# Gathering a layer's expert rows in the next layer, and pacing its scatters

## The edit

The second layer's scatters are no longer issued at once: one or two go behind each of the first 44 attention steps, each group after the step's scores have been read. The expert tiles start at step 46 instead of 24 and end at step 127. At the layer's end only the first four chunks are gathered. The other 28 chunks are gathered by GpSimd in the third layer, two chunks (four indirect DMAs) in each round at step 18, and VectorE adds a round's two chunks behind steps 1, 5, 8 and 9, one add each, before that sequence is read at step 11. The tables of positions and weights and the buffers of gathered rows now live across layers.

```diff
@@ layer1
-    A0, AL = 24, 82
-    C0, CL = A0 + AL + 3, 20
+    A0, AL = 46, 82
...
-            for i in range(TOP * CH):
-                scatter_pool(pool, q, xbuf, sent, i)
+            for n in range(A0 - 2):
+                if n >= 1:
+                    A.wait_taken(pool, n - 1)
+                for i in share(TOP * CH, A0 - 2, n):
+                    scatter_pool(pool, q, xbuf, sent, i)
             for i in range(WB):
                 s.ys_stored[i].wait(pool, 16 * (TILES // WB))
-            for c in range(CH):
-                gather_pool(pool, q, s, ybuf, gathered, c)
+            for c in range(GB):
+                gather_pool(pool, g, s, ybuf, g.back_landed, c)
...
-                ch.wait(max(kept[NC * of:NC * (of + 1)]) or 1)
...
-                for c in share(CH, CL, n - C0):
-                    experts_part(c)
-        s.next_layer()
@@ layer2
+ADDS = (1, 5, 8, 9)
...
+                        elif item == ("wide_k", 1):
+                            for c in range(NC * n + GB, min(NC * (n + 1) + GB, CH)):
+                                gather_pool(pool, g, s, ybuf, gathered, c)
...
+                def experts_part(i):
+
+                    n, k = batch(rd, "ahead"), i % TOP
+                    c = NC * n + i // TOP
+                    if c >= CH:
+                        return
+                    if k == 0:
+                        dve.wait_ge(gathered[c % GB], 16 * TOP * (c // GB + 1))
+                    else:
+                        dve.wait_ge(added, TOP * c + k)
+                    dve.scalar_tensor_tensor(out=g.x_all[:, c, :], in0=g.back[:, c % GB, k, :], scalar=g.mix[:, k, c:c + 1],
+                                             in1=g.x_all[:, c, :], op0=ALU.mult, op1=ALU.add).then_inc(added, 1)
+                    if k == TOP - 1:
+                        dve.wait_ge(added, TOP * (c + 1))
+                        dve.memset(st.pad[:, :], 0.0).then_inc(s.mixed.sem, 1)
...
                     for item in beside(rd, t):
                         do(item)
+                    if t in ADDS and "ahead" in KINDS[rd[0]]:
+                        experts_part(ADDS.index(t))
```

More of the change, by code:

```diff
@@ L719, in sorting_signals, with sorting_buffers @@
     return s
-def sorting_buffers(sb, CH, width):
+def sorting_buffers(g, sb, CH, width):
     q = Names()
@@ L741, in sorting_buffers @@
     q.rboth = sb("rboth", [P, CH])
-    q.mix = sb("mix", [P, TOP, CH])
+    q.mix = g.mix
     q.hot = sb("hot", [P, TOP, CH, E])
@@ L748, in sorting_buffers @@
     q.posf = sb("posf", [P, TOP, CH])
-    q.pos = sb("pos", [P, TOP, CH], U32)
+    q.pos = g.pos
     q.over = sb("over", [P, E, CH])
@@ L762, in sorting_buffers @@
     q.ys = sb("y_tile", [P, WB, D])
-    q.back = sb("back", [P, GB, TOP, D])
+    q.back = g.back
     return q
@@ L976, in sem @@
             return ctx.enter_context(nc.semaphore("l1_" + name))
-        q = sorting_buffers(sb, CH, 2 * HID + HC + D)
+        q = sorting_buffers(g, sb, CH, 2 * HID + HC + D)
         W_DOWN, W_BUP, W_BDOWN = HID, 2 * HID, 2 * HID + HC
@@ L1047, in layer1 @@
         sent = sem("sent")
-        gathered = [sem(f"gathered{i}") for i in range(GB)]
         rrow_ready = sem("rrow_ready")
@@ L1329, in take_y @@
                                   ALU.add).then_inc(s.ys_ready.sem, 1)
-            kept = [0] * CH
             def take_output(of):
@@ L1335, in take_output @@
                 x = g.x_all[:, of * NC:(of + 1) * NC, :]
-                ch.wait(max(kept[NC * of:NC * (of + 1)]) or 1)
                 C.took(dve.tensor_tensor(x, x, chunks(b[:, 0:S]), ALU.add), ("out", of))
                 C.wait_taken(dve, ("out", of))
[L1339 to L1351, removed]
+                dve.tensor_tensor(x, x, over_chunks(w["bout1"][:, :]), ALU.add)
             keys(("k", 0, 0))
@@ L1546, in wait_earlier, with layer2 @@
             eng.wait_ge(t, self.before(rd, i) + 1)
-def layer2(nc, g, B):
-    w = g.w
+def layer2(nc, g, B, ybuf):
+    w, s = g.w, g.sorting
+    CH, TILES = NC * B, sorted_tiles(NC * B * P)
     with ExitStack() as ctx:
@@ L1630, in layer2 @@
         ahead_chain = sem("ahead_chain")
+        gathered = g.back_landed
+        added = sem("added")
         qk_chain = [sem(f"qk_chain{l}") for l in range(DEPTH)]
@@ L2286, in sem @@
             return ctx.enter_context(nc.semaphore("l3_" + name))
-        q = sorting_buffers(sb, CH, 3 * HID)
+        q = sorting_buffers(g, sb, CH, 3 * HID)
         bq_one = sb("bq_one", [P, FB])
@@ L2716, in program @@
         hold(ctx, 0, SHARED)
+        g.pos = ctx.enter_context(nc.sbuf_tensor("pos", [P, TOP, NC * B], U32))
+        g.mix = ctx.enter_context(nc.sbuf_tensor("mix", [P, TOP, NC * B], FP32))
+        g.back = ctx.enter_context(nc.sbuf_tensor("back", [P, GB, TOP, D], FP32))
         g.x_all = ctx.enter_context(nc.sbuf_tensor("x_all", [P, NC * B + RC, D], FP32))
@@ L2734, in program @@
         g.written = ctx.enter_context(nc.semaphore("written"))
+        g.back_landed = [ctx.enter_context(nc.semaphore(f"back_landed{i}")) for i in range(GB)]
         n_loads = [0] * 4
@@ L2797, in program @@
         if 2 in PHASES:
-            layer2(nc, g, B)
+            layer2(nc, g, B, ybuf)
+            g.sorting.next_layer()
         if 3 in PHASES:
```

## What the kernel has to compute

```python
xn = _layernorm(x)
x = x + _L1_attn_ref(xn, ...) + _L1_ffn_ref(xn, ...)   # alibi attention, 16 heads; 8 experts, top 2
xn = _layernorm(x)
x = x + _L2_attn_ref(xn, ...) + _L2_ffn_ref(xn, ...)   # two-way forgetting attention; two local-attention blocks

def _L1_ffn_ref(x, gate_w, w1, b1, w2, b2):
    gate_probs = softmax(xf @ gate_w.T)
    topk_scores, topk_idx = top_k(gate_probs, 2)
    topk_scores = topk_scores / sum(topk_scores)
    h = relu(einsum('td,ehd->teh', xf, w1) + b1)
    expert_out = einsum('teh,edh->ted', h, w2) + b2
    out = einsum('ted,te->td', expert_out, combine)
```

## Where the time went without the edit

| | |
|---|---|
| median of 3 runs | 3242.56 us (3234.95 to 3244.84) |
| profiled execution: time, span | 3245.88 us, 3244.1 us |
| TensorE busy | 2763.1 us (85%) |
| VectorE busy | 2074.9 us (64%) |
| ScalarE busy | 1803.6 us (56%) |
| GpSimd busy | 865.7 us (27%) |
| mean granted TensorE clock | 0.921 |

### Its profile

The page is one execution under the profiler, slowest core; times in us unless marked ns, Lnnn a source line. Parts: engine busy times, 40 slices in busy tenths (PEclk is TensorE's granted clock), DMA queues, the critical chain, the costliest instruction groups (busy, mean ns, idle before and its releaser), DMA issues. The chain is left out here.

```text
span 3244.1 us, 67843 instructions
## 1 busy us (share of the span) xinstructions
PE 2763.1 (85%) x25934; PEld 2041.7 (63%) x25934; DVE 2074.9 (64%) x6115; ACT 1803.6 (56%) x3624; POOL 865.7 (27%) x877
## 2 busy tenths in 40 slices
PE   6862788888758899999999999999999756999965
PEld 5751466666435566666666666666666445899953
DVE  4541433333444676667776667776667457999998
ACT  1220344444214566667666666666666347888886
POOL 2226000000421222212222212222212135333377
PEclk8855899999769999999999999999999867999987
DMA  6111134443110000000000000000000001666611
GB/s 185 27 20 47 39 117 126 124 124 123 36 47 6 11 5 8 12 12 12 12 2 12 12 12 12 12 2 12 12 12 12 6 13 47 200 200 201 198 48 46
DMA packets 104320, 175.12 MB, mean 54 GB/s; under 512 B 16417, under 2 KB 73281, under 8 KB 103873
## 3 DMA queue, kind: packets, MB, share of 16 engines
q1 hardware_dynamic: 95808, 153.98, 16.0%
q0 software_dynamic: 8192, 16.79, 1.8%
HBM read 131.00 MB, written 26.74 MB: 49 GB/s over the span
## 5 line engine op out<-in xcount | busy, mean ns | idle before, releaser
L266 DVE TENSOR_REDUCE l_tops<-bank 128x2 f32<-128x256 f32 (+1 forms) x384 | 196.7, 512 | 284.5 <-PE bank L247 167.7
L1948 POOL TENSOR_TENSOR l_rinv<-l_ssm,w_neg_half 128x8 f32<-128x8 f32 x128 | 210.0, 1641 | 609.5 <-DVE l_ssm L2214 609.4
L247 PE MATMUL bank<-l_qm,l_kT 32*128 32x128 f32 (+1 forms) x3072 | 368.7, 358 | 1.2 <-issue 0.8
L247 PE MATMUL bank<-l_kT,l_qT 32*128 32x128 f32 (+1 forms) x3072 | 369.0, 359 | 0.6 <-DVE l_qm L1308 0.6
L235 PE MATMUL bank<-masks,ident 128*128 128x256 bf16 x1536 | 248.8, 280 | 122.0 <-DVE l_tops L267 62.2
L1975 ACT ACTIVATE l_probsT<-bank 128x768 f32<-128x768 f32 x256 | 207.7, 811 | 205.1 <-PE bank L247 204.3
L235 PEld LDWEIGHTS bank<-masks,ident 128*128 128x128 bf16 x1536 | 143.8, 99 | 218.1 <-DVE l_tops L267 121.8
L825 POOL DMA_INDIRECT l_back<-sorted_y,l_pos x128 | 123.9, 968 | 559.0 <-DMA sorted_y<-l_y_tile 491.3
L247 PEld LDWEIGHTS bank<-l_kT,l_qT 32*128 32x128 f32 x3072 | 209.1, 192 | 85.6 <-issue 71.8
L1228 ACT ACTIVATE l_probsT<-bank 128x768 f32<-128x768 f32 x128 | 103.8, 811 | 275.7 <-PE bank L247 162.8
L2590 DVE RECIPROCAL l_rden<-l_den 128x256 f32<-128x256 f32 x128 | 224.0, 1750 | 35.6 <-ACT l_den L2517 25.6
(11 more groups left out here) (337 smaller groups left out, 7346.9 us busy)
## 6 DMA issues: line engine op xcount, KB each, us to landing
l_expert<-in_experts SPq DMA_DIRECT2D x72, 768.0 KB, 4.1
l_expert<-in_experts SPq DMA_DIRECT2D x72, 578.0 KB, 3.5
l_x_tile<-sorted_x SPq DMA_DIRECT2D x144, 64.0 KB, 4.1
sorted_y<-l_y_tile SPq DMA_DIRECT2D x144, 64.0 KB, 3.6
l_v_half<-l_v SPq DMA_DIRECT2D x32, 264.0 KB, 3.2
sorted_x<-x_all SPq DMA_DIRECT2D x18, 256.0 KB
l_v_half<-l_v SPq DMA_DIRECT2D x32, 132.0 KB, 3.1
l_x<-in_x SPq DMA_DIRECT2D x8, 256.0 KB, 4.2
```

The source lines that it names most:

```text
L247: lasts.append(pe.matmul(bank[:, at:at + n * P], lhs[:, c * P:(c + 1) * P], rhs[:, x0 * P:(x0 + n) * P], start=False, stop=(i == 1), skip_ ...
L266: dve.tensor_reduce(tops[:, 0, :], two[:, :, 0:s], AX.X, ALU.max)
L1948: pool.tensor_tensor(rinv[:, i, :], ssm[:, i, :], g.neg_half[:, 0:LH], ALU.pow).then_inc(rinv_ready[l], 1)
```

## On the chip

The kernel now needs 2.8% less time.

The kernel takes 3154.03 us (median of 8 runs, 3143.83 to 3164.76) where it took 3243.91: ratio 0.9723, 95% interval 0.9702 to 0.9743, so 90 us less. The profiled execution took 3160.95 us, its span is 3159.2 us.

A forecast was written before the change was run, and what follows sets the result against it. The prediction took the second layer, where the change acts first, as bound by neither an engine nor a queue, and the third by TensorE. It summed 100 us saved less 23, or 77 to 85, to 3162 us, range 3130 to 3208.

The forecast's parts named there:

- The attention stands at the burst of scatters and not when they are paced; 60 us saved less 10 to 15: Second layer's scatters: 65 us counted as lost, 270 to 335; pacing saves 60 us, less 10 to 15 that remain.
- The second layer's end, 107 us of attention under gathers and adds at half the matmul rate, gets some 55 us shorter: Second layer's end, 835 to 942 us: without gathers and adds, 107 us take about 50, saving some 55.
- VectorE's 64 adds cost the third layer 13 us, half of their 26: Third layer: 64 adds are 22 us of VectorE, perhaps 26 with waits; TensorE bounds it, so half counts, 13 us.
- The gathers cost it 5 to 15 us: Third layer: gathers, four a round, hold up other engines and cost 5 to 15 us.
- If each gather or scatter held the attention for a microsecond even when paced, the kernel would end at 3270 us: Strongest way to lose: scatters give nothing back, third layer pays 56 and 26 against 55 saved; 3270 us; slower 0.05.
- The gains: Second layer: scatter pacing and the shorter layer end together make it end about 100 us earlier.
- the cost: Third layer: adds and gathers together take back 23 us.

## Review

### Why the prediction was right, and where its terms were off

The main cause: GpSimd's back-to-back indirect DMAs made TensorE's semaphore signals late, and the change broke up the run of 64 scatters and took the gathers, which had come in runs of up to ten, out of the second layer's end. The 64 scatters in a row had stopped the attention for some 65 us; with the scatters put back in one burst and all else as changed, the kernel took 3222.7 us instead of 3154.0, so the pacing is worth 68.7 of the 90 us. Moving the gathers and adds, with the expert tiles starting later, is worth the remaining 21.7 (3244.4 us before against 3222.7): it takes 65 us from the second layer and costs 41 in the third, whose rounds, one sequence each, grew from 97.6 to 100.2 us or more. Gathers in fours held TensorE's signals there too: without the 56 gathers the kernel took 3118.3 us, and with the same gathers one by one, 3.6 us apart, 3121.5.

Point by point, of a forecast of 3162 us (3130 to 3208), faster, against 3154.0 measured:

- *The attention stands at the burst of scatters and not when they are paced; 60 us saved less 10 to 15.* The reading was right, though it had no name for what the engines waited for, and the term too small: 68.7 us. The paced scatters disturb less than allowed for. The attention takes 98.3 us for steps 14 to 46 among them, 3.07 a step, and took 93.5 us for the same steps with the scatters already over, 2.92 a step: 0.15 us on 44 steps, 7 us.
- *The second layer's end, 107 us of attention under gathers and adds at half the matmul rate, gets some 55 us shorter.* It got 65 shorter: from step 14 to step 134, 504.4 us with the move and the scatters in a burst against 579.0, less 9.6 us which the layer's end now takes longer (15.6 us from the last attention output to the third layer's first copy, against 6.0 before), where the first eight gathers are still being issued when the attention has ended.
- *VectorE's 64 adds cost the third layer 13 us, half of their 26.* Too much: with the gathers taken out and the adds left, the layer took 1519.5 us against 1513.1 before, 6.4 us; with the adds taken out instead it took 9 us less than with both, 2 of them from a higher clock in its first round. The round that only adds took 97.9 us against 97.6.
- *The gathers cost it 5 to 15 us.* This is the step that failed in size. They cost 34.3 us (1553.8 with them, 1519.5 without), 0.61 us for each of 56. The forecast priced them as four short disturbances on an engine with time to spare. In fact each run of four held up TensorE's signals: in 12 rounds of the trace VectorE waited 3.9 to 4.6 us there and ScalarE 1.7 to 2.4 us, and a round grew from 97.6 to 100.2 us. In four rounds the granted clock fell as well, to a mean of 0.97 or 0.98, and they took 101.3 or 102.9 us; the forecast had no term for that.
- *If each gather or scatter held the attention for a microsecond even when paced, the kernel would end at 3270 us.* It didn't: paced scatters cost 7 us for 64, and gathers one step apart nothing that can be measured. The share of truth in it, that gathers in a row are dear in the third layer too, is the 34 us.

The gains were put 27 us too low (100 for the second layer, 127 measured) and the cost 18 too low (23 against 41); the two errors have opposite signs, so that the sum of -81 us came near the -90 measured; that it came so near was luck, that the kernel got faster was not. The order of magnitude of each was in the trace of before, but the split of the third layer's cost between adds and gathers was not: there the adds were blamed most and cost least.

The sign that would have told more was there too. Under the gathers of the second layer VectorE had waited 37.5 us for "remote" in 8 waits, the same unnamed releaser as at the scatters. The waits view before, 760 to 940 us (engine, line, waited for: us in total, times, longest):

```profile
DVE l_tops L266 <- remote: 37.5, 8, 7.5
```

That is the price list for gathers close together, and the move kept them close together, four by four.

What stays open: whether the signal itself is held or the matmul's write ahead of it. The records show the start of a matmul and the arrival of its signal, nothing between. Nor was separated how much of the second layer's 65 us was late signals, how much the lower clock there (0.68 to 0.83 from 820 to 940 us before) and how much the tiles' later start. Of how many indirect DMAs in a row it takes, the runs show single ones 3.6 us apart, groups of one to three among the attention's steps, four in a row and 64 in a row 1.25 us apart; nothing was tried between four and 64 with all else alike.

### What to carry to other kernels

Where an engine waits for a releaser that the trace can't name, compare the start of the instruction that raises the semaphore with the recorded arrival: a late signal looks like idle time of three engines and like nothing at all on the one that causes it. Indirect DMAs from GpSimd should be given to the other engines' work one at a time, each behind an event of the step it stands in; in the third layer that alone was worth 33 us for the same 56 gathers, nearly as much as leaving them out (36). And when work is moved from a stage where it is in the way to one with time to spare, move its spacing too: what an engine's busy time says of the price (22 us of adds cost 6, 54 us of gathers cost 34) is not what the neighbours pay.

### What the runs showed of the hardware that was not expected

TensorE's signals are late under runs of indirect DMAs: by up to 34 and 54 us in a run of 64 (matmul at 268.45, signal at 303.19 us), by up to 3.1 us in a run of four, by up to 2.2 us among paced groups of one to three, and by 0.41 us at most beside single ones that start 3.6 us apart. Signals of ScalarE, VectorE and GpSimd were at most 0.012 us behind in the same traces. TensorE goes on to later matmuls until it needs an answer.

The late signals arrive in the order of their matmuls. In the run of 64 before, they came one by one, 11.2 us apart (303.19, 314.39, 325.59 us), and the last four within 0.16 us (340.45 to 340.61), 8.3 us after the scatters' last data packet had ended (332.15). With the scatters put back in one burst it was the same: 302.75 and 313.95 us, then four from 342.05 on, 8.3 us after the last packet (333.77). So the hold outlasts the data's movement there; what the signals wait for in those 8 us, no record shows. The DMA engines are no part of an explanation by load: they were 16% busy in the burst, and 35 to 50% in the tile stage, where no signal was late.

The Trainium skill, in "SBUF — State Buffer", section "Who interferes with whom", says that a DMA never contends with a compute engine, and names VectorE's hold on the ports shared with GpSimd as what can delay a GpSimd DMA. The trace doesn't show that delay: a scatter occupied GpSimd for 0.96 us (median) both in the kernel with the burst, where VectorE stood, and in the one that paces the second layer's scatters. It shows an influence the other way round, of the DMAs on a compute engine's signals, of which that section doesn't speak; here the measurement decides.
